# Graph attention, second layer: the place of the first turn among the products of TensorE

### Which function is being tuned?

```python
def gat_conv(x, src, dst, W, a_src, a_dst, bias):
    h = (x @ W).reshape(n, H, C)                  # H = 4, C = 256
    al_s = jnp.einsum('nhc,hc->nh', h, a_src)
    al_d = jnp.einsum('nhc,hc->nh', h, a_dst)
    e = jax.nn.leaky_relu(al_s[src] + al_d[dst], NEG_SLOPE)
    w = jnp.exp(e - jax.ops.segment_max(e, dst, num_segments=n)[dst])
    alpha = w / jax.ops.segment_sum(w, dst, num_segments=n)[dst]
    out = jax.ops.segment_sum(h[src] * alpha[:, :, None], dst, num_segments=n)
    return out.reshape(n, H * C) + bias
...
h = jax.nn.relu(gat_conv(x, src, dst, W1, a_src1, a_dst1, b1))
h = jax.nn.relu(gat_conv(h, src, dst, W2, a_src2, a_dst2, b2))
return h @ Wfc + bfc
```

### What does the change do?

In the second layer the products of chunk 5 stand before the first turn of the next item, where they stood behind it. The first layer is as it was.

```diff
                 else:
-                    product(h0[:, :], p, (4,), 0, D)
+                    product(h0[:, :], p, (4, 5), 0, D)
                     turn(i + 1, 1 - p, 0)
-                    product(h0[:, :], p, (5, 6), 0, D)
+                    product(h0[:, :], p, (6,), 0, D)
                     turn(i + 1, 1 - p, 1)
                     product(h0[:, :], p, (7,), 0, D).then_inc(S["h0_done"], 1)
```

### What does the profiler show before the change?

How to read it: one execution, slowest core, us unless ns; L and a number is a source line. 1 busy time by engine, 2 the same in 40 slices (tenths; PEclk the granted TensorE clock), 3 DMA queues, 4 the chain that set the end, 5 groups by cost and what they waited for, 6 DMA issues and landing times. The chain is left out here.

```text
span 4026.0 us, 78544 instructions
## 1 busy us (share of the span) xinstructions
PE 3717.7 (92%) x20988; PEld 3127.7 (78%) x20988; DVE 2511.0 (62%) x7699; ACT 2019.1 (50%) x5055; POOL 997.3 (25%) x1370
## 2 busy tenths in 40 slices
PE   3699999999929999999999969999996899999997
PEld 1599999999829999999999946666664677777775
DVE  9666666666575555555555567777775566666665
ACT  0466666666524454444544446666663343443442
POOL 0333331000042222222222233333332122222221
PEclk9999999999959999999999979999998999999998
DMA  1234343333222222222222234444444323323320
GB/s 64 63 137 134 134 141 131 136 131 136 108 80 83 87 86 88 83 83 89 84 89 84 77 121 132 133 132 131 132 135 118 102 89 101 104 89 99 104 83 35
DMA packets 236893, 419.86 MB, mean 104 GB/s; under 512 B 34730, under 2 KB 116778, under 8 KB 236858
## 3 DMA queue, kind: packets, MB, share of 16 engines
q1 hardware_dynamic: 190138, 293.91, 23.0%
q10 hardware_dynamic: 24896, 84.03, 5.3%
q0 software_dynamic: 21824, 41.50, 3.5%
HBM read 254.25 MB, written 188.37 MB: 110 GB/s over the span
## 5 line engine op out<-in xcount | busy, mean ns | idle before, releaser
L1321 PE MATMUL ps_h<-w_next,features_t_parts 128*128 128x346 f32 (+2 forms) x7680 | 1545.7, 347 | 0.0
L1321 PEld LDWEIGHTS ps_h<-w_next,features_t_parts 128*128 128x128 f32 x7680 | 1238.2, 189 | 109.7 <-issue 53.0
L1120 ACT ACTIVATE features_t<-ps_t,bias_c 128x128 f32<-128x128 f32 x1296 | 370.6, 369 | 279.5 <-PE ps_t L1315 272.8
L739 PE MATMUL ps_h<-w,x_norm_t 128*128 128x346 f32 x2844 | 466.5, 321 | 1.6 <-DVE x_norm_t L648 1.6
L1062 POOL TENSOR_TENSOR features_t_parts<-features_t,features_t_parts 128x512 fp32r<-128x512 f32 x160 | 204.1, 1276 | 1052.0 <-ACT features_t_parts L1127 1052.0
L739 PEld LDWEIGHTS ps_h<-w,x_norm_t 128*128 128x128 f32 x2844 | 458.1, 189 | 8.4 <-issue 1.9
L1106 ACT ACTIVATE weights_steep<-ps_b,exponent_shifts 128x64 f32<-128x64 f32 x656 | 215.7, 329 | 490.3 <-DVE exponents L1218 490.3
L1205 DVE TENSOR_REDUCE edge_max<-ps_b 128x4 f32<-128x256 f32 x164 | 68.8, 420 | 398.1 <-PE ps_b L1291 398.1
L1243 DVE SCALAR_TENSOR_TENSOR state<-state,base_scale,ps_a 128x256 f32<-128x256 f32 x648 | 266.9, 472 | 1.9 <-PE ps_a L1307 1.9
L1927 PE MATMUL ps_rot<-g_xn_t,wq 128*128 128x512 f32 x960 | 244.9, 405 | 14.9 <-DMA g_xn_t<-x_norm_t_parts 14.9
L1962 PE MATMUL ps_rot<-mix_out_w,g_q_parts 128*128 128x512 f32 x960 | 243.3, 402 | 1.7
(11 more groups left out here) (353 smaller groups left out, 5893.6 us busy)
## 6 DMA issues: line engine op xcount, KB each, us to landing
state<-h_table SPq DMA_DIRECT2D x166, 520.0 KB, 3.5
h_table<-next_rows SPq DMA_DIRECT2D x80, 520.0 KB, 2.7
h_table<-h_rows ACTq DMA_DIRECT2D x79, 520.0 KB
g_xn_t<-x_norm_t_parts SPq DMA_DIRECT2D x80, 512.0 KB, 6.1
x_norm_t_parts<-x_norm_t ACTq DMA_DIRECT2D x79, 512.0 KB, 3.5
x_sum_rows<-x_sums SPq DMA_DIRECT2D x82, 256.0 KB
gnn_out<-next_rows SPq DMA_DIRECT2D x80, 256.0 KB, 2.1
x_sums<-x_sum SPq DMA_DIRECT2D x79, 256.0 KB, 3.0
```

What stands on the lines that cost most here:

```text
L739: last = e.matmul(o, xt[:, p, a, k * P:(k + 1) * P], w[:, b, k, c0:c1], start=(k == 0 and n == 0), stop=(k == KD - 1 and n == 2))
L1120: last = e.activation(ff[:, j, b * P:(b + 1) * P], pst[:, b * P:(b + 1) * P], ACT.Relu, bias=bcol[:, 4 * j + b:4 * j + b + 1])
L1321: last = e.matmul(out, ft[:, p, a, k * P:(k + 1) * P], w[:, b, k, c0:c1], start=(k == 0 and n == 0), stop=(k == KH - 1 and n == 2))
```

### How long did it take before?

| what | value |
|---|---|
| median of 3 runs | 4026.35 us (4025.38 to 4028.09) |
| profiled execution | 4027.59 us, its span 4026.0 us |
| TensorE matmul busy | 3717.7 us, 92% of the span |
| VectorE, ScalarE, GpSimd busy | 2511.0, 2019.1, 997.3 us |
| store of the second layer's rows (`gnn_out`) | issued 80 times, once for each item of the loop |
| 2600 to 2800 us, inside the second layer | TensorE busy 192.79 us of 200, granted clock 1.00 |

### What was expected?

TensorE's order of products and a ring through VectorE, TensorE and ScalarE bound an item together; 8.67 + 0.78 = 9.45 us per item, a pair 18.9 in place of 18.0, +36 us over 40 pairs: 4062 us, range 4048 to 4072.

### What happened to the run time?

Change in run time: +0.53%.

The changed kernel takes 4047.76 us, the median of 5 runs (4046.41 to 4048.16), against 4026.35 us before (4023.62 to 4028.09). The ratio is 1.0053, with a 95% interval of 1.0038 to 1.0068: slower by 21 us.

A forecast was written before the change was run, and what follows sets the result against it.

The forecast's parts named there:

- the second turn waits for the features: Second layer: features must leave the one turning bank first; TensorE arrives at about 1.1 us and stands for 0.78 us.
- the wait it removes: Before the first turn, every second item: TensorE stands 0.66 us for the combined rows, 23.6 us in 36 waits.
- the low part leaves no slack behind the second turn: Low part ends at 2509.07 us, next product starts at 2509.12; everything from the second turn on keeps its distance.
- TensorE's path is the item's 8.67 us: Second layer, first turn to first turn: 8.67 us was the base to which the moved chunk was added.
- a chunk of 0.78 us comes on top: Before the next first turn: the moved chunk makes every item 9.45 us, a pair 18.9 in place of 18.0.
- the chunk of 0.78 us covers the whole wait of 0.66 us: Before the first turn, every second item: the moved chunk fills all of TensorE's wait for the combined rows.
- other side: Second turn: if ScalarE's read could come earlier, only 40 times 0.66 us counts, 4000 us; chance of faster 0.05.
- VectorE's ring: Second layer: VectorE combines rows, TensorE turns the first half, ScalarE makes features, VectorE the low part, which the next item needs.

### Why was the prediction right in its direction and wrong in its size?

The main cause: the moved chunk stretched TensorE's own path through an item from about 8.50 to 9.22 us. The chunk was taken out of the stretch between the first turn and the next item's first product, but that stretch can't shrink, because two waits in it hang on the features of the first half: the second turn waits until they are read out of the shared bank, and the next product waits for their low part. After the change the trace lists a wait of 0.53 us in front of every second turn, and the short item grew from 8.67 to 9.22 us. Over 40 short items that is 22 us; measured were 21.

- Forecast: slower, because the second turn waits for the features while the wait it removes is only in every second item. Right. TensorE's wait for the combined rows (23.6 us in 36 waits) is listed no more, and one for the features (38.6 us in 72 waits) came. The second turn kept its distance, 1.89 us forecast and 1.88 measured.
- Forecast: the low part leaves no slack behind the second turn. Right, and needed for the reading. With a bank of its own for the second turn alone, the kernel stayed at 4048.09 us, and the wait stood in front of the product that needs the low part (0.51 us). With the matmuls that need only the high part put first as well, it took 4030.15 us, near the time before: the two limits together hold the price. Not all of that is the low part, though: this second edit alone brought the kernel to 4036.83 us with the wait at the second turn still there. It also moved the spread of the logits off a third wait, for VectorE's logits; how much of the gain is that wait was not tried.
- Forecast: TensorE's path is the item's 8.67 us, and a chunk of 0.78 us comes on top, 9.45 us for every item, +36 us. This step failed, in both terms. The 8.67 us was taken for TensorE's own path, since the trace lists no wait in the short item. It was VectorE's time. The combined rows were ready at 2512.73 + 1.65 = 2514.38 us, and the turn started at 2514.51, the same 0.13 us behind them as in the item with the listed wait (2505.71 and 2505.84). With one matmul moved in place of three, the short item grew by 0.08 us, not by 0.24, and the kernel took 4028.88 us. The chunk was priced from the same stretch, nine matmuls in 2.33 us, which held about 0.16 us of this hidden wait. Where TensorE doesn't wait, twelve take 2815.58 - 2812.69 = 2.89 us, so a chunk takes 0.72 us, and nine take 2.17. The rows, of the kernel before and then of the kernel after:

```profile
2504.07 1.64 DVE L1243 SCALAR_TENSOR_TENSOR state<-state,base_scale,ps_a 128x256 f32<-128x256 f32 x4
...
2512.73 1.65 DVE L1243 SCALAR_TENSOR_TENSOR state<-state,base_scale,ps_a 128x256 f32<-128x256 f32 x4
...
2514.50 0.42 PEld L1315 LDWEIGHTS ps_t<-ident,state 128*128 128x128 f32 x4 [0.40 <-issue]
```

```profile
2812.69 3.05 PE L1321 MATMUL ps_h<-w_next,features_t_parts 128*128 128x512 f32 x12
2815.58 0.60 PE L1315 MATMUL ps_t<-ident,state 128*128 128x128 f32 x4
```

- Forecast: the chunk of 0.78 us covers the whole wait of 0.66 us in the long item. It didn't. The real wait was 9.33 - 8.50 = 0.83 us and the chunk 0.72, so the long item stayed VectorE's, with about 0.1 us of wait that the trace doesn't list.
- The sum with the measured terms: TensorE's path is 9.22 us after and 9.22 - 0.72 = 8.50 us before. The short item goes from 8.67 to 9.22. The long one is set by VectorE in both, 9.33 and about 9.31. Times 40 this is 0.55 x 40 - 0.02 x 40 = 21 us. The forecast was 0.23 us too high in the short item and 0.14 us in the long one, 15 us over 40 pairs, where the times differ by 14 (4062 and 4047.76 us).
- Forecast, other side: if the second turn's distance could shrink, only the removed wait would count, 4000 us. The kernel with both limits taken off answers it: 4030.15 us, not 4000. VectorE's ring puts the wait for the combined rows back (27.1 us in 36 waits).

### What carries over to other kernels?

Before work is moved in front of a wait, look at what the waiting instruction releases. If the next waits on the same engine hang on the same result, the wait is not filled but moved behind the work, and the work comes on top. Price an engine's own path from an item in which it truly doesn't wait; where two engines' periods alternate and are nearly equal, take the longer of the two for each item, and don't add to the measured one.

When one of several limits that end together is taken off, expect no gain: here a bank of its own for the second turn gave nothing alone, and 18 us together with the matmuls of the high part put first. And an edit may take off more than the limit it was made for: the high part first, alone, gave 11 us, most of it behind the two limits.

### What did the runs show of the hardware?

A wait can hide in a row that lists no idle time. In the short item of the kernel before, TensorE's turn shows no wait, but its weight load starts at the same moment as its matmul (2514.50 and 2514.51 us), and the distance to the rows before is 0.16 us too long. Where TensorE is free to go on, the load starts 0.24 us ahead of the first transpose (2519.16 and 2519.40 us in the kernel after). The Trainium skill, "TensorE: Matmul & The Clock Gate", section "Step-by-step: what each phase is for", says that TensorE pulls weight loads ahead of matmuls that are still running, if the row groups don't conflict or the load goes to the background weight buffer. This trace agrees for the free turn, with the 0.24 us; which of the two conditions held it doesn't show. A load that is not ahead was the sign of the wait. With one matmul moved, where TensorE came only just later than the combined rows, the load was 0.11 us ahead (2819.40 and 2819.51 us).

A handover from VectorE's combine to TensorE's turn took 0.13 us from the end of the one to the start of the other, in both kinds of item of the kernel before.
